# Cross-attention ends in another order, batch 0's returns copied by ScalarE, products without a reader in other places

## What was changed

TensorE's order at the end of the three cross-attentions is another one; the two copies of batch 0's returned slots go from VectorE to ScalarE, between its copies for batch 1; one product without a reader is new in the ternary layer, and in the alignment layer there are two at its start in place of one behind the second layer's values.

```diff
@@ x_pe
             turn_back(0, 0)
             values(1, 4, 5, 6, 7)
-            turn_back(0, 1)
             values(1, 8, 9, 10, 11)
             turn_out(1, 0)
+            turn_back(0, 1)
             turn_out(1, 1)
             project(0, 0)
+            turn_back(1, 0)
             project(0, 1)
-            turn_back(1, 0)
             project(1, 0)
@@ x_act
-            act.wait_ge(o_psum[1], SLOTS * i + 1)
-            sc.activation(oS[1][:, 0, :], O_BANK[1][0][:, :], ACT.Copy).then_inc(xo_sb[1], 1)
-            act.wait_ge(o_psum[1], SLOTS * (i + 1))
-            sc.activation(oS[1][:, 1, 0:2 * P], O_BANK[1][1][:, 0:2 * P], ACT.Copy).then_inc(xo_sb[1], 1)
-            sc.activation(oS[1][:, 1, 2 * P:S], O_BANK[1][1][:, 2 * P:S], ACT.Copy).then_inc(xo_sb[1], 1)
+            def keep_out(s, cols):
+                act.wait_ge(o_psum[1], SLOTS * i + s + 1)
+                sc.activation(oS[1][:, s, cols], O_BANK[1][s][:, cols], ACT.Copy).then_inc(xo_sb[1], 1)
+            def keep_back(b, s, part=0):
+                act.wait_ge(back_psum[b], N_XN[b] * i + s + part + 1)
+                cols = columns_of(b, s, part)
+                sc.activation(oS[b][:, s, cols], T_BANK[b][s][part][:, cols], ACT.Copy).then_inc(back_sb[b], 1)
+            keep_out(0, slice(0, S))
+            keep_back(0, 0)
+            keep_out(1, slice(0, 2 * P))
+            keep_out(1, slice(2 * P, S))
+            keep_back(0, 1)
             if k != 6:
                 sc.activation(table[:, :], zeros[:, :], ACT.Silu)
             for s in range(SLOTS):
                 for part in range(PARTS(1, s)):
-                    ...
+                    keep_back(1, s, part)
@@ x_dve
-            def keep_back(b, s):
-                dve.wait_ge(back_psum[b], N_XN[b] * i + s + 1)
-                v.tensor_copy(oS[b][:, s, :], O_BANK[b][s][:, :]).then_inc(back_sb[b], 1)
...
-            keep_back(0, 0)
-            keep_back(0, 1)
             normalise(1, 0)
             normalise(1, 1)
@@ bit_pe
             keys_pe(pe, 1)
+            keep_busy(bank[0][0][:, :], 1)
             turn_y(0)
@@ mono_pe
+            keep_busy(bank[0][1][:, :], 2)
             for b in range(B):
                 te.matmul(seen[b], ones_row[0:1, :], ...)
             values_pe(pe, 1)
-            keep_busy(bank[0][1][:, :], 1)
```

More of the change, by code:

```diff
@@ L757, in x_act @@
                 for part in range(PARTS(1, s)):
-                    act.wait_ge(back_psum[1], N_XN[1] * i + s + part + 1)
-                    cols = columns_of(1, s, part)
-                    sc.activation(oS[1][:, s, cols], T_BANK[1][s][part][:, cols], ACT.Copy).then_inc(back_sb[1], 1)
+                    keep_back(1, s, part)
         def x_dve(dve, k):
```

## What the kernel has to compute

```python
x = x + L0_xcond(layernorm(x), ctx)     # cross-attention, 16 heads of 8
x = x + L0_ffn(layernorm(x))            # feed-forward, ternary weights
x = x + L1_xcond(ctx, layernorm(x))     # alignment layer: masked softmax over 77 keys, tanh
x = x + L1_ffn(layernorm(x))            # feed-forward, 4-bit weights
x = x + L2_xcond(layernorm(x), ctx)     # cross-attention
x = x + L2_ffn(layernorm(x))            # mixture of experts
x = x + L3_xcond(layernorm(x), ctx)     # cross-attention
x = x + L3_ffn(layernorm(x))            # two local-attention layers with gated feed-forward
# a cross-attention:
q, k, v = x @ Wq.T + bq, ctx @ Wk.T + bk, ctx @ Wv.T + bv
p = softmax((q @ k.T * tau + delta) / sqrt(8))
out = (p @ v) @ Wo.T + bo
```

## Where the time went without the edit

| what | us |
|---|---|
| median of three runs | 570.32 |
| the profiled execution, its own time | 570.01 |
| span of its trace | 568.2 |
| TensorE matmul busy | 506.4 (89%) |
| VectorE busy | 373.8 (66%) |
| ScalarE busy | 262.8 (46%) |
| mean granted TensorE clock | 0.969 of full speed |

### Profiler output for the unedited kernel

How to read it: one execution, slowest core, us unless ns; L and a number is a source line. 1 busy time by engine, 2 the same in 40 slices (tenths; PEclk the granted TensorE clock), 3 DMA queues, 4 the chain that set the end, 5 groups by cost and what they waited for, 6 DMA issues and landing times. The chain is left out here.

```text
span 568.2 us, 9701 instructions
## 1 busy us (share of the span) xinstructions
PE 506.4 (89%) x3824; PEld 334.2 (59%) x3825; DVE 373.8 (66%) x889; ACT 262.8 (46%) x576; POOL 122.8 (22%) x153
## 2 busy tenths in 40 slices
PE   4899779967989899999989989989899889879897
PEld 3555447635564547566745536667774557667754
DVE  5887986899685865555577679954544299734462
ACT  2165673342346232222125456566653355676641
POOL 5632103100300100000015028760000078600010
PEclk9999797789899999999999999999999999999999
DMA  8500000000000000000070000140000000500000
GB/s 301 218 1 1 2 2 0 0 1 0 2 1 1 1 1 0 2 0 1 0 277 1 1 0 1 22 113 2 1 3 0 0 1 1 134 1 3 2 1 37
DMA packets 6088, 16.14 MB, mean 28 GB/s; under 512 B 2145, under 2 KB 3178, under 8 KB 5275
## 3 DMA queue, kind: packets, MB, share of 16 engines
q1 hardware_dynamic: 6042, 15.52, 8.5%
HBM read 11.27 MB, written 0.52 MB: 21 GB/s over the span
## 5 line engine op out<-in xcount | busy, mean ns | idle before, releaser
L396 POOL TENSOR_TENSOR rstd<-veps,neg_half 128x4 f32<-128x4 f32 x20 | 21.2, 1061 | 321.8 <-DVE veps L362 321.8
L1670 PE MATMUL bank<-late_buf,yT 128*128 128x512 f32 x96 | 44.9, 601 | 6.6 <-ACT yT L1810 3.5
L1636 POOL TENSOR_TENSOR rotAbuf<-qnbuf,wdT_buf 128x512 f32<-128x512 f32 x32 | 40.1, 1275 | 48.9 <-issue 29.2
L1524 ACT ACTIVATE big<-bank,w_mb 128x512 f32<-128x512 f32 x32 | 22.0, 687 | 59.5 <-PE bank L1464 59.5
L1584 DVE SCALAR_TENSOR_TENSOR big<-bank,w_mb,big 128x512 f32<-128x512 f32 x32 | 24.0, 750 | 31.4 <-ACT big L1524 31.4
L1843 ACT ACTIVATE prT<-bank,mx 128x128 f32<-128x128 f32 x128 | 34.8, 386 | 11.1 <-DVE mx L1970 11.1
L773 DVE TENSOR_REDUCE qnbuf<-bank 128x8 f32<-128x616 f32 (+1 forms) x36 | 35.4, 1012 | 3.8 <-PE bank L566 3.0
L1501 PEld LDWEIGHTS bank<-late_buf,big 128*128 128x128 f32 x256 | 30.6, 192 | 6.6 <-issue 6.5
L1463 PE MATMUL bank<-yT,late_buf 128*128 128x512 f32 x64 | 33.1, 599 | 0.0
L1464 PE MATMUL bank<-yT,late_buf 128*128 128x512 f32 x64 | 32.7, 592 | 0.0
L1670 PEld LDWEIGHTS bank<-late_buf,yT 128*128 128x128 f32 x96 | 16.8, 189 | 25.0 <-issue 12.9
(11 more groups left out here) (305 smaller groups left out, 1138.8 us busy)
## 6 DMA issues: line engine op xcount, KB each, us to landing
late_buf<-in_mL SPq DMA_DIRECT2D x3, 1024.0 KB
big<-big SPq DMA_DIRECT2D x4, 520.0 KB, 5.9
big<-big SPq DMA_DIRECT2D x4, 390.0 KB, 4.0
late_buf<-in_lLqkv SPq DMA_DIRECT2D x1, 1536.0 KB, 6.6
w_keys<-in_keys SPq DMA_DIRECT2D x1, 979.5 KB
w_query<-in_query SPq DMA_DIRECT2D x1, 768.0 KB, 6.5
late_buf<-in_lLw SPq DMA_DIRECT2D x1, 682.0 KB, 8.7
X<-in_x SPq DMA_DIRECT2D x2, 256.0 KB, 5.1
```

The costliest lines, as they stand in the source:

```text
L1524: sc.activation(big2[b][:, (2 + c % 2) * S:(3 + c % 2) * S], bank[b][0][:, :], ACT.Silu, bias=W["mb1"][:, e, f:f + 1]).then_inc(silu_sb[b], 1)
L1636: gp.tensor_tensor(rotA[b][:, a, :, :], qn[b][:, a, :, :], tabC[:, t, a:a + 1, :].to_broadcast([P, LH, LD]), ALU.mult)\
L1670: ins = te.matmul(bank[b][j][:, :], yT[b][:, t * P:(t + 1) * P], W["lLqkv"][:, l, j * LHD:(j + 1) * LHD], start=True, stop=True)
```

## On the chip

New time over old: 0.9886, so faster.

The changed kernel takes 565.33 us (median of 8 runs, 564.02 to 567.63), the kernel before beside it 571.37 us. The ratio is 0.9886, 95% interval 0.9857 to 0.9914: 1.1% faster.

The account below looks back on a forecast made before the run. At an attention's end TensorE runs in order and batch 1's tail bounds it. From 570.3 us, less 2.4 for three ends and 1 for the ternary and alignment layers, came 566.9 us, 8 times in 10 between 562.3 and 571.0.

Parts of the forecast that it names:

- The new order lets batch 1 start its end earlier: Cross-attention ends: batch 1's last four value products start about 0.6 us earlier, and VectorE's reciprocal can follow as much earlier.
- Turning batch 1 back ahead of batch 0's second projection takes 0.5 us more off: Cross-attention ends: turning batch 1 back before project(0, 1) takes another 0.5 us off its wait; projection from 324.96 to about 324.0.
- VectorE's two copies of 0.68 us go to ScalarE and fall into its waits: Cross-attention ends: the two copies of 0.68 us leave VectorE and fall into waits on ScalarE.
- Batch 0's addition comes 0.2 us later, VectorE's work on batch 0 then holds batch 1's addition, so 0.8 us an end: Cross-attention ends: batch 0's later addition and statistics hold VectorE; addition at 327.11 comes to about 326.3, 2.4 us over three ends.
- The ternary layer's product fits its wait, and the clock there leaves some time to win: Ternary layer: the product, some 0.9 us, falls into a 1.18 us wait; clock gain shares 1 us with the alignment layer.
- Two products at the start of the alignment layer delay nothing if the clock holds: Alignment layer: two products run during VectorE's statistics; 1 us counted with ternary clock, some 4 us if whole layer at higher level.
- The case for slower: Three products at lower level, alignment turns 1.8 us later, ternary wait overrun by 0.6 us, ends return nothing: 572.7 us.

## Review

### Why the prediction was right, and where its sizes were off

The main cause is the attention ends. With the new order and ScalarE's copies alone, and all products without a reader as before, the kernel took 567.37 us against 571.38 us, ratio 0.9921 (0.9891 to 0.9950), out of 0.9886 for the whole change. The traces show the mechanism three times over, once at each attention's end: from ScalarE's last exponential to batch 1's first addition an end took 8.31 us and takes 7.02 us.

- **The new order lets batch 1 start its end earlier: right.** The last value products no longer stand behind a turn back that waits for VectorE, start 0.71 us earlier, and batch 1's reciprocal, for which VectorE sat idle, comes 0.72 us earlier; 0.6 us had been forecast.
- **Turning batch 1 back ahead of batch 0's second projection takes 0.5 us more off: right, and too small.** The turn back came 1.51 us earlier (+3.36 in place of +4.87 us after the last exponential), 0.79 us more than the reciprocal. With TensorE's order alone, and VectorE still copying, it came 0.78 us earlier although the reciprocal came 0.33 us later.
- **VectorE's two copies of 0.68 us go to ScalarE and fall into its waits: right, but the forecast put no price on leaving them where they were.** Moved to ScalarE alone they gave 572.82 us, ratio 1.0022 (0.9989 to 1.0055); VectorE's idle time ahead of the reciprocal grew from 0.89 to 2.33 us instead. With the new order alone the second copy held the reciprocal back, +2.77 in place of +1.72 us with both. So they pay only with the order: order alone 0.51 us an end, copies alone none, both 1.3 us.
- **Batch 0's addition comes 0.2 us later, VectorE's work on batch 0 then holds batch 1's addition, so 0.8 us an end: the wait was right, the addition's place is the term that was mis-sized.** VectorE does go without idle time from batch 0's addition over its statistics to batch 1's first addition. But batch 0's addition came 0.18 us earlier (+4.89 in place of +5.07). Before, it followed VectorE's normalisation of batch 1 without idle time; that normalisation now comes some 0.7 us earlier, and the addition's new wait of 0.64 us for the projection behind batch 1's turn back does not use that up. These 0.4 us are most of the 0.5 us by which an end gave more than forecast. Batch 1's first addition moved by 1.3 us, and three ends are worth 3.9 us (3 x 1.3), not 2.4.
- **The ternary layer's product fits its wait, and the clock there leaves some time to win: right; that this product wins it is not shown.** The product takes 1.07 us and the wait behind it shrinks from 1.18 to 0.35 us. VectorE is busy 24.5 of 25.5 us in that layer, so what the clock costs hangs on where it falls. With the new ends the layer took 25.54 us at full clock and 25.58 us with a short fall early in it (0.93), but 26.03 us with a longer early one (0.87, without the product) and 26.19 us with a late one (0.93, with the product), where VectorE waited 0.99 us for TensorE in place of 0.35 us. So of the 1.63 us by which the layer became shorter, 1.05 us are the attention end and some 0.6 us the clock. In the three traces with the product the early fall is gone; in two of them the late one came in its place.
- **Two products at the start of the alignment layer delay nothing if the clock holds: right, and it held.** The layer went from 18.91 us at a clock of 0.82 to 17.01 us at 1.00. Before, its turns began 2.6 us after the power of batch 1's norm ended (90.69 against 88.08), behind products at the lower level; after, 1.2 us (85.41 against 84.23). That the one product merely left its place ahead of the turns does not explain it: with the new ends and that product in its old place the turns began 5.60 us into the layer, earlier than the 6.12 us with the whole change, and the layer took 17.34 us, as the clock fell there. In all three traces with two products at the start the clock stayed at 1.00, in the five without them it was 0.82 to 0.90. In the kernel's time this is not clear of noise: all products alone gave ratio 0.9974 (0.9944 to 1.0004). On top of the new attention ends they are worth less: without the two at the start the layer took 17.34 us and 17.76 us in two traces, since the earlier ends alone already shortened the stretch at the lower level. Why they do is open. For this and the ternary layer's clock 1 us had been forecast, and some 4 us with the whole alignment layer at the higher level. It was there throughout, and the traces give 1.9 us for it and some 0.6 us for the ternary layer's clock.

The forecast of 566.9 us is 1.6 us above the median of 565.3 us. The gain was further off: 3.4 us were forecast and 6.0 us measured. The forecast started from 570.3 us, the median of three executions, and eight gave 571.4 us, so part of the closeness is luck. "Within 1%" had been given 0.68 and "faster by over 1%" 0.25; the ratio of 0.9886 lies just beyond that line, with an interval that reaches to both sides of it. By the traces 3.9 us of the 6.0 us between the medians are the ends, between 0.3 and 1.9 us the alignment layer and up to some 0.6 us the ternary layer's clock; the rest is within the intervals.

The traces of single executions must not be subtracted as a whole. Their difference of 4.8 us holds 1.9 us that the execution of before lost ahead of the first attention's end, where the code is the same, and some 4 us that the execution of after lost later, in the third attention and the two local attentions, where the clock fell. Hence the comparison from a common event, and of several kernels' traces.

The case for slower, in which the three products run at the lower level, the alignment layer's turns come 1.8 us later and the ends return nothing, did not come about: in the trace of the whole change all three ran at the higher level (1.07 us for one, 1.94 us for two).

### What to carry to other kernels

Where one engine takes two chains alternately in a fixed order, ask of every entry whether it waits for another engine while work of the other chain is ready behind it, and move the waiting entry back; then check that the engine that must answer is not held by something less urgent, since the two halves of this change gave 0.5 and 0 us an end apart and 1.3 us together. Products that nobody reads, placed to keep the clock up, shortened the layer in which TensorE sets the pace (18.91 to 17.01 us); in the layer in which VectorE does, the clock at best returned some 0.6 us and the product did not keep it up in two traces of three. In the whole kernel's time neither is clear of noise here. Compare single traces from a common event on, never by their spans.

### What the runs showed of the hardware

TensorE's clock was granted at its lower level, half of full, in stretches that come in one execution of the same code and not in another. Four microseconds near the start, ahead of anything that the change touches, in the trace of before (columns as in the stretches above):

```profile
28.00:32.00 4.00, 4.00 (x39) 2.88 (x38) 3.08 (x6) 0.78 (x4) 3.83 (x5) 0.62 0.00 0
```

The same four microseconds after, where the clock did not fall; of the eight traces three show this fall:

```profile
28.00:32.00 4.00, 3.75 (x49) 2.63 (x44) 3.29 (x5) 2.37 (x5) 3.69 (x6) 1.00 0.00 0
```

It also stayed down under load. From 85.97 to 91.97 us of before, in the alignment layer, TensorE is busy the whole time by the profile, at half the clock:

```profile
85.97:91.97 6.00, 6.00 (x20) 4.15 (x20) 4.86 (x17) 0.19 (x1) 2.93 (x4) 0.50 0.00 0
```

Ahead of that fall TensorE had worked with short waits of 0.3 to 1.1 us through the second half of the ternary layer, at full clock; no long pause stands before it. The Trainium skill, TensorE: Matmul & The Clock Gate, Part 1: The HAM clock gate, says that the throttled state is the default and that activity releases it, and, as measured there in three kernels, that only two levels occur. The rows agree on the two levels, with 0.50 and 1.00 in every stretch that no change falls into; as to the release, the 6.00 us above were busy by the profile throughout and stayed at 0.50.
